# Norm statistics computed at the end of the block ahead, and a context stage with its rotary product on VectorE

**Profile.** How to read it: one execution, slowest core, us unless ns; L and a number is a source line. 1 busy time by engine, 2 the same in 40 slices (tenths; PEclk the granted TensorE clock), 3 DMA queues, 4 the chain that set the end, 5 groups by cost and what they waited for, 6 DMA issues and landing times. The chain is left out here.

```text
span 2699.6 us, 43627 instructions
## 1 busy us (share of the span) xinstructions
PE 2322.4 (86%) x15622; PEld 1231.7 (46%) x15622; DVE 1824.3 (68%) x2539; ACT 1154.9 (43%) x2422; POOL 1232.7 (46%) x695
## 2 busy tenths in 40 slices
PE   2688899996999889799999598889799999772778
PEld 2354344444555456344445354446344445341444
DVE  5665777764666767777774666657777775458665
ACT  2346445453444433255455244433245455333443
POOL 4350578783000445278788000654268788124410
PEclk9978899997999879799999699979799999885879
DMA  3012000001221011000000122011000000101011
GB/s 70 16 37 74 1 2 1 1 1 40 62 60 41 20 44 62 7 1 2 1 2 1 46 63 58 10 59 61 9 1 1 1 1 1 46 23 25 14 36 47
DMA packets 70410, 71.03 MB, mean 26 GB/s; under 512 B 34134, under 2 KB 51634, under 8 KB 69782
## 3 DMA queue, kind: packets, MB, share of 16 engines
q1 hardware_dynamic: 70238, 68.73, 8.9%
HBM read 65.86 MB, written 2.69 MB: 25 GB/s over the span
## 5 line engine op out<-in xcount | busy, mean ns | idle before, releaser
L1324 ACT ACTIVATE L_xattn_pr<-banks 128x400 f32<-128x400 f32 x1056 | 475.2, 501 | 551.6 <-PE banks L1236 542.0
L1353 DVE TENSOR_REDUCE L_xattn_top<-banks 128x4 f32<-128x1928 f32 x210 | 443.1, 2110 | 200.5 <-PE banks L1195 200.5
L1183 POOL TENSOR_TENSOR L_xattn_total_w<-L_xattn_total_w,L_xattn_pr 128x800 f32<-128x800 f32 x288 | 542.7, 1884 | 59.1 <-ACT L_xattn_pr L1324 38.4
L1248 PE MATMUL banks<-L_xattn_pr,kv_tok 128*64 128x400 f32 x2112 | 445.5, 501 | 0.4
L1236 PE MATMUL banks<-L_xattn_q_hh,kv_hl 128*64 128x400 f16 x2112 | 362.8, 340 | 2.8 <-ACT L_xattn_pr L1324 2.8
L1236 PE MATMUL banks<-L_xattn_q_l,kv_h 128*64 128x400 f16 x2112 | 357.6, 335 | 0.0
L414 POOL MEMSET L_attn_v<- 100x4096 f32 x3 | 10.5, 3514 | 482.0 <-POOLq L120 482.0
L1236 PEld LDWEIGHTS banks<-L_xattn_q_hh,kv_hl 128*64 128x64 f16 x2112 | 117.4, 108 | 237.9 <-ACT L_xattn_pr L1324 145.2
L1630 PE MATMUL banks<-L_ffn_src_h,L_ffn_gu_h 128*128 128x400 f16 x584 | 197.5, 338 | 14.5 <-DVE L_ffn_src_l L1779 14.4
L1630 PE MATMUL banks<-L_ffn_src_l,L_ffn_gu_h 128*128 128x400 f16 x584 | 197.2, 338 | 0.0
L1630 PE MATMUL banks<-L_ffn_src_h,L_ffn_gu_l 128*128 128x400 f16 x584 | 197.1, 337 | 0.0
(11 more groups left out here) (277 smaller groups left out, 4492.2 us busy)
## 6 DMA issues: line engine op xcount, KB each, us to landing
L_ffn_gu<-in_L_ffn_gu SPq DMA_DIRECT2D x73, 256.0 KB, 2.6
L_xattn_raw<-in_L_xattn_raw SPq DMA_DIRECT2D x32, 384.0 KB, 2.9
L_ffn_dn<-in_L_ffn_dn SPq DMA_DIRECT2D x65, 128.0 KB, 2.0
L_xattn_raw<-in_L_xattn_raw SPq DMA_DIRECT2D x16, 288.0 KB, 2.7
L_xattn_rkr<-in_L_xattn_rkr SPq DMA_DIRECT2D x48, 64.0 KB, 3.0
ctx_raw<-in_ctx SPq DMA_DIRECT2D x8, 352.0 KB
L_xattn_kct<-in_L_xattn_kct SPq DMA_DIRECT2D x16, 96.0 KB, 2.7
L_attn_wo<-in_L_attn_wo SPq DMA_DIRECT2D x4, 256.0 KB, 4.2
```

Of the source, the lines that this page charges most:

```text
L1183: pool.tensor_tensor(to, to, weights_of(LT * v + t), ALU.add).then_inc(sums, 1)
L1248: ins = pe.matmul(k.banks[DL * c:DL * (c + 1), PV, 0:NT], values, weights[:, c * NT:(c + 1) * NT], start=t == 0, stop=t == LT - 1)
L1324: act.activation(weights_of(u)[0:m, c * NT:(c + 1) * NT], k.banks[0:m, c, 0:NT], ACT.Exp)\
L1353: dve.tensor_reduce(top3[:, 4 * p:4 * p + n], k.banks[:, TOPS:TOPS + n, 0:TOP], X, ALU.max)\
```

**Old kernel.**

| what | before |
|---|---|
| time, median of 3 runs | 2699.3 us (2697.12 to 2705.83) |
| time of the profiled execution | 2701.35 us |
| its span | 2699.6 us |
| busy: TensorE, VectorE, ScalarE, GpSimd | 86%, 68%, 43%, 46% |
| mean granted TensorE clock | 0.909 |
| first VectorE instruction of the context block | 15.17 us from the start |
| start of the L0 attention's first projection | 98.47 us |
| roots of the norms (L150) | 12, at 92.95 us to 2590.97 us |

**Task.**

```python
def _layernorm(x, axis=-1, eps=1e-05):
    m = jnp.mean(x, axis=axis, keepdims=True)
    v = jnp.var(x, axis=axis, keepdims=True)
    return (x - m) / jnp.sqrt(v + eps)
...
        kv_rope = kv_c * cos[None] + _rotate_half(kv_c) * sin[None]   # the context's rotary product
...
    x = x + _L0_attn_ref(_layernorm(x, axis=-1), L0_attn_Wqkv, L0_attn_Wo)
    x = x + _L0_xattn_ref(_layernorm(x, axis=-1), ctx_512, ...)
    x = x + _L0_ffn_ref(_layernorm(x, axis=-1), ...)
    ...                                                                # twelve such lines
```

**Patch.** The row statistics of a norm are taken by the block in front of it, and its function table is loaded there by ScalarE. In the context stage VectorE does the whole rotary product, two batches ahead of the split, ScalarE makes the second float16 copy, and the clearing of `kv_h1` is divided between VectorE and GpSimd in the setup block.

```diff
 
+    def row_sums(self, dve, b):
+
+
+        dve.bn_stats(self.ln_stats[:, b, :], self.x[:, b, :]).then_inc(self.ln_summed, 1)
+
+    def row_moments(self, dve, b):
+
+
+        dve.wait_ge(self.ln_summed, B * self.ln_calls + b + 1)
+        dve.bn_aggr(self.ln_mv[:, b, :], self.ln_stats[:, b, :]).then_inc(self.ln_var, 1)
+
...
@@ -73,7 +85,7 @@
...
-def setup(k, loads, clear):
+def setup(k, loads, clear, blank):
...
             dve.wait_ge(s_credit, 3)
+            blank(dve, k.sem("ctx_blanked_too"), slice(B // 2 * L, None))
+
+        @block.gpsimd
+        def _(pool):
+            blank(pool, k.sem("ctx_blanked"), slice(0, B // 2 * L))
 
...
@@ -128,11 +145,6 @@
 
         @block.vector
         def _(dve):
-            with dve.Fori(0, B) as b:
-                dve.bn_stats(k.ln_stats[:, b, :], k.x[:, b, :]).then_inc(k.ln_summed, 1)
-            dve.wait_ge(k.ln_summed, sums + B)
-            for b in range(B):
-                dve.bn_aggr(k.ln_mv[:, b, :], k.ln_stats[:, b, :]).then_inc(k.ln_var, 1)
             dve.wait_ge(k.ln_std, n + 1)
             dve.reciprocal(k.ln_rstd[:, :], k.ln_root[:, :]).then_inc(k.ln_recip, 1)
             dve.wait_ge(k.ln_recip, n + 1)
@@ -145,7 +157,6 @@
 
         @block.scalar
         def _(act):
-            act.activation(k.ln_warm[:, n:n + 1], k.eps[0:S, :], ACT.Sqrt)
             act.wait_ge(k.ln_var, B * (n + 1))
             act.activation(k.ln_root[:, :], k.ln_mv[:, :, 1], ACT.Sqrt, bias=k.eps[0:S, :]).then_inc(k.ln_std, 1)
             with act.Fori(0, B // LN_SLOTS) as i:
...
+                act.preload_act_table(ACT.Sqrt)
 
...
+
+                def measure(b):
+                    dve.wait_ge(sem["added"], b + 1)
+                    k.row_sums(dve, b)
+                    k.row_moments(dve, b)
...
                         denominators(s + 2)
                     if s >= 3 and s % 2 == 1:
                         add((s - 3) // 2)
+                    if s >= UNITS - 2:
+                        measure(2 * (s - UNITS + 2))
+                        if s <= UNITS:
+                            measure(2 * (s - UNITS + 2) + 1)
+                measure(B - 1)
...
             sp.dma_start(raw[:, j, 0:LT - 1, :],
...
             dve.memset(raw[:, :, LT - 1, :], 0.0).then_inc(cleared, 1)
-        setup(k, first_loads, clear)
+
+        def blank(eng, made, at):
+            eng.memset(k.kv_h1[0:DL, at], 0.0).then_inc(made, 1)
+            eng.wait_ge(made, 1)
+            eng.memset(k.kv_h1[0:2, at], 1.0).then_inc(made, 1)
+        setup(k, first_loads, clear, blank)
...
 
             @block.gpsimd
             def _(pool):
-                pool.wait_ge(tables, 32)
-
-                def scale(i, j, first):
-                    pool.wait_ge(loaded[j], 32 * i + 32)
-                    if not first:
-                        pool.wait_ge(roped, CTX_SLOTS * i + j - 1)
-                    pool.tensor_tensor(c_part[:, j % 2], raw[:, j], cos[:, :, :], ALU.mult).then_inc(scaled, 1)
-                for j in range(CTX_SLOTS):
-                    scale(0, j, j < 2)
-                with pool.Fori(1, B // CTX_SLOTS) as i:
-                    for j in range(CTX_SLOTS):
-                        scale(i, j, False)
-                pool.memset(k.kv_h1[0:DL, :], 0.0).then_inc(blanked, 1)
-                pool.wait_ge(blanked, 1)
-                pool.memset(k.kv_h1[0:2, :], 1.0).then_inc(blanked, 1)
                 for last in (k.last_hl, k.last_h1, k.last_tok):
                     pool.memset(last[:, :, :], 0.0).then_inc(blanked, 1)
...
@@ -574,32 +586,36 @@
                     dve.wait_ge(loaded[j], 32 * i + 32)
                     dve.tensor_tensor(s_part[:, :, 0:HL], raw[:, j, :, HL:DL], sin[:, :, 0:HL], ALU.mult).then_inc(parts, 1)
                     dve.tensor_tensor(s_part[:, :, HL:DL], raw[:, j, :, 0:HL], sin[:, :, HL:DL], ALU.mult).then_inc(parts, 1)
-                    dve.wait_ge(parts, 2 * b + 2)
-                    dve.wait_ge(scaled, b + 1)
-                    dve.tensor_tensor(k.kv_tok[:, b], c_part[:, j % 2], s_part[:, :, :], ALU.add).then_inc(roped, 1)
+                    dve.tensor_tensor(c_part[:, :, :], raw[:, j], cos[:, :, :], ALU.mult).then_inc(parts, 1)
+                    dve.wait_ge(parts, 3 * b + 3)
+                    dve.tensor_tensor(k.kv_tok[:, b], c_part[:, :, :], s_part[:, :, :], ALU.add).then_inc(roped, 1)
                     dve.wait_ge(roped, b + 1)
 
                 def split(i, j):
                     b = CTX_SLOTS * i + j
+                    k.row_sums(dve, b)
                     dve.wait_ge(high, b + 1)
                     at = bass.ds(b * L, L)
-                    dve.tensor_copy(k.kv_h1[DL:2 * DL, at], k.kv_hl[DL:2 * DL, at])
                     bank = KV_BANKS * (j % 2)
                     got = k.banks[DL:2 * DL, bank:bank + KV_BANKS, :].rearrange("p a c -> p (a c)")[:, 0:L]
                     dve.tensor_tensor(k.kv_hl[DL:2 * DL, at], got, k.kv_hl[DL:2 * DL, at], ALU.subtract).then_inc(low, 1)
                 def slots(i, last):
                     for j in range(CTX_SLOTS):
-                        if j + 1 < CTX_SLOTS:
-                            rope(i, j + 1)
+                        if j + 2 < CTX_SLOTS:
+                            rope(i, j + 2)
                         elif not last:
-                            rope(i + 1, 0)
+                            rope(i + 1, j + 2 - CTX_SLOTS)
                         split(i, j)
                 rope(0, 0)
+                rope(0, 1)
                 with dve.Fori(0, B // CTX_SLOTS - 1) as i:
                     slots(i, False)
                 slots(B // CTX_SLOTS - 1, True)
-
-                dve.wait_ge(blanked, 5)
+                for b in range(B):
+                    k.row_moments(dve, b)
+
+                dve.wait_ge(blanked, 3)
+                dve.wait_ge(second, B)
                 dve.wait_ge(low, B)
                 for last, keys in ((k.last_hl, k.kv_hl), (k.last_h1, k.kv_h1)):
                     dve.tensor_copy(last[:, :, 0:L_LAST],
@@ -621,6 +637,8 @@
                     act.wait_ge(turned, b + 1)
                     got = k.banks[:, KV_BANKS * j:KV_BANKS * (j + 1), :].rearrange("p a c -> p (a c)")[:, 0:L]
                     act.copy(k.kv_hl[:, bass.ds(b * L, L)], got).then_inc(high, 1)
+                    act.wait_ge(high, b + 1)
+                    act.copy(k.kv_h1[DL:2 * DL, bass.ds(b * L, L)], k.kv_hl[0:DL, bass.ds(b * L, L)]).then_inc(second, 1)
                 double(0, 0, True)
                 double(0, 1, True)
                 keep_high(0, 0)
@@ -630,6 +648,7 @@
                     double(i, 1, False)
                     keep_high(i, 0)
...
+                act.preload_act_table(ACT.Sqrt)
 
...
+
+                def measure(b):
+                    dve.wait_ge(sem["added"], b + 1)
+                    k.row_sums(dve, b)
+                    k.row_moments(dve, b)
...
                         if s == 13:
                             add_output(b - 1)
+                        if s == OUTPUT + 4:
+                            measure(b - 1)
                     if s == 9:
...
                     normalize(last, slice(c * NT // CHUNKS, (c + 1) * NT // CHUNKS))
                 add_output(B - 1)
+                measure(B - 1)
...
                                    scale=f.sc_d[:, c:c + 1] if scales else OUT_SCALE).then_inc(s["out"], 1)
+            if normed_next:
+                act.preload_act_table(ACT.Sqrt)
...
@@ -1786,6 +1816,14 @@
                 dve.wait_ge(s["turned"], b + 1)
                 dve.tensor_tensor(k.x[:, b, :], k.x[:, b, :], k.banks[0:S, 4 + b % 4, 0:D], ALU.add)\
                    .then_inc(s["added"], 1)
+                if normed_next and b >= 1:
+                    dve.wait_ge(s["added"], b)
+                    k.row_sums(dve, b - 1)
+            if normed_next:
+                dve.wait_ge(s["added"], B)
+                k.row_sums(dve, B - 1)
+                for b in range(B):
+                    k.row_moments(dve, b)
     k.clear("ffn")
...
+                act.preload_act_table(ACT.Sqrt)
 
...
                         attend(b)
+                    if b >= B:
+                        measure(2 * (b - B))
+                        measure(2 * (b - B) + 1)
                     if b >= 3:
                         add(b - 3)
+                measure(B - 2)
+                measure(B - 1)
```

More of the change, by code:

```diff
@@ L118, in layer_norm @@
     k.ln_calls += 1
-    sums, norm, tr, cp = B * n, B * n, LN_SLOTS + B * n, LN_SLOTS + B * n
+    norm, tr, cp = B * n, LN_SLOTS + B * n, LN_SLOTS + B * n
     with nc.Block() as block:
@@ L512, in context @@
         cos, sin = sb("cos", [P, LT, DL]), sb("sin", [P, LT, DL])
-        c_part, s_part = sb("c_part", [P, 2, LT, DL]), sb("s_part", [P, LT, DL])
+        c_part, s_part = sb("c_part", [P, LT, DL]), sb("s_part", [P, LT, DL])
         twice = sb("twice", [P, 2, LT, 2, DL])
@@ L517, in context @@
         doubled, turned = k.sem("ctx_doubled"), k.sem("ctx_turned")
```

(12 more changed lines are left out.)

**Estimate beforehand.** TensorE was taken to wait on a cross-engine chain in the context stage and on VectorE's statistics in twelve norms; savings of 26 and 38 us gave 64, or 2635 us, and a 3 us allowance made it 2638, range 2622 to 2656.

**Outcome.** The kernel now needs 2.5% less time.

The changed kernel takes 2631.35 us (median of 4 runs, 2628.74 to 2635.13), the kernel before 2698.38 us beside it: ratio 0.9753, 95% interval 0.9733 to 0.9773, 67 us by the medians. The profiled execution took 2628.74 us and its span is 2626.8 us.

What follows compares the result with a forecast made beforehand.

Steps and rivals of the forecast that it cites:

- context: start of the last copies: Context stage: rotating two batches ahead lets the last copies begin near 61 us instead of 86.93, saving about 26 us.
- first norm, last copies to root: First norm: all 4.9 us saved, 4.6 from first statistic to root plus 0.3 of entry.
- norm behind a context attention (3): Norms behind the three context attentions: one batch's statistics stay, about 0.65 us, so each saves 4.2 us.
- norm behind a self-attention (4): Norms behind the four self-attentions: two batches' statistics stay, so each saves 3.6 us.
- norm behind the feature attention: Norm behind the feature attention: two batches' statistics stay, so it saves 3.6 us.
- norm behind a feed-forward (3): Norms behind the three feed-forwards: row sums lengthen the additions by 3.4 us, aggregates add 0.65; each saves 0.9 us.
- given back to late weights and a lower clock: Whole kernel: 3 us taken off the gain for weights landing late and a possibly lower granted TensorE clock.
- The context's bound: Context stage: with rotation two ahead, VectorE's own work binds at 5.1 us a batch, 41 us for eight.
- The context's tail: End of the context stage: about 5 us beyond the eight batches' 41 us before the last copies begin.
- The feed-forwards: Last additions of the three feed-forwards: row sums lengthen the eight, 2.73 us before, by 3.4 us.
- The reserve of 3 us: Whole kernel: allowance for late weights and a lower TensorE clock, raising the forecast from 2635 to 2638 us.
- The strongest way to the other side: Long matmul stages: a granted clock lower by 2.5% cancels the gain, leaving 2705 us; slower by over 0.3% given 0.02.

**Why the prediction was right, and where its terms were off.**

The forecast was 2638 us, in a range of 2622 to 2656; 2631.35 us were measured. The cause of the 67 us is that two kinds of pause went away which no other engine's work had covered: in the context stage a chain through four engines and float16 copies that stood behind GpSimd's clearing (the new context stage alone saves 32 us), and in the norms the row statistics, which now run mostly inside waits of the block ahead (the new norms alone save 34 us). Both mechanisms were as forecast. The sizes that missed all erred to the same side, a gain put too small, so no error made up for another. Term by term, read from the two traces:

| step | said | read |
|---|---|---|
| context: start of the last copies | 26 us earlier | 28.7 (86.93 to 58.19) |
| first norm, last copies to root | 4.9 | 4.95 (6.02 to 1.07) |
| norm behind a context attention (3) | 4.2 each | 4.2 (5.22 to 0.98) |
| norm behind a self-attention (4) | 3.6 each | 3.8 (5.23 to 1.39, L0) |
| norm behind the feature attention | 3.6 | 4.0 (11.14 to 7.13) |
| norm behind a feed-forward (3) | 0.9 each | 1.8 (7.98 to 6.20, L0) |
| given back to late weights and a lower clock | 3 in all | 0.5 to one late load; 1.35 to load issues, for another reason |

The readings sum to 28.7 + 4.95 + 12.7 + 15.4 + 4.0 + 5.3 - 1.35 - 0.5 = 69.2 us. The measured interval is 61 to 72, and the two profiled executions differ by 72.8.

**The context's bound, right.** The prediction said that with the rotation two ahead VectorE's own 5.1 us a batch bind. The trace after shows 5.08 us and no idle time. With the rotary product (rotation) put back to one batch ahead and nothing else changed, a batch takes 7.5 us again and the kernel 2646.98 us, 15.6 more. In the trace the last copies begin 15.95 us later, so with the other edits in place this order of two calls is the larger part of the context's 28.7 us. Moving only the clearing took the kernel before from 2696.35 to 2685.55 us, the smaller part: the last copies begin 11.8 us earlier. Between that kernel and the one with the rotation put back they begin at 75.17 and 74.14 us. These two differ in who makes the cosine product (VectorE now) and the second float16 copy (ScalarE now) and in the norm's row sums and aggregates, so the change of engines is worth only 1 to 1.6 us by itself. It lengthens the chain's period (7.15 to 7.5 us) and shortens the start, where the first sine product took 2.11 us beside GpSimd's product and takes 0.51 alone. Whether two batches ahead would do as well with the product left on GpSimd was not tried.

**The context's tail, too long.** The prediction allowed 5 us beyond the eight batches' 41. From the first work at 15.03 us to 58.19 it was 43.2, so about 2. Behind the last rotation VectorE waited only 0.27 and 1.55 us for ScalarE's high copies, and 0.6 us went to the aggregates (mean and variance of each row out of its sums). This is the missing 2.7 us.

**The feed-forwards, half of their gain missed.** The prediction let each batch's row sums lengthen its addition by their full 0.43 us, which makes 0.77 us a pair; the trace shows 0.66, since each instruction starts about 0.1 us before the one ahead ends.

**The reserve of 3 us, right in a small part.** It stood for late weights and a lower TensorE clock. Of the twelve norms one is now followed by a matmul that waits for a late load, in front of the feature attention: 0.5 us. The clock took nothing, as the next paragraph shows. The larger loss, 1.35 us, was one that the prediction did not name, the issuing: in front of the L0 context attention SyncE needs 6.3 us for twelve loads, which the longer norm had covered, and the next block starts only behind them.

**The strongest way to the other side**, that a lower granted clock in the matmul stages pays the gain back, did not come. (The prediction put it at 2.5% and 2705 us; 2.5% of 2638 us makes 2704, which is more than the gain.) From 5 to 6 us into the L0 attention, the first stage behind the first norm, to the end, the mean granted clock was 0.90 before and 0.92 after, in one profile each. In the last 15 to 17 us of the L0 attention it was 0.75 before and 1.00 after. Stretch, its length, busy time of each engine, granted clock, DMA share and GB/s, before and then after:

```profile
160.00:177.00 17.00, 14.85 (x144) 8.85 (x132) 8.15 (x14) 6.63 (x13) 5.76 (x4) 0.75 0.00 1
103.60:2699.60 2596.00, 2291.23 (x15503) 1207.41 (x15502) 1766.31 (x2465) 1126.76 (x2393) 1192.19 (x677) 0.90 0.09 25
```

```profile
127.00:142.00 15.00, 11.31 (x136) 6.78 (x132) 11.63 (x29) 7.57 (x14) 5.61 (x4) 1.00 0.01 1
71.00:2626.80 2555.80, 2280.76 (x15502) 1200.52 (x15500) 1758.61 (x2465) 1122.25 (x2382) 1191.29 (x677) 0.92 0.09 26
```

The clock in that last stretch is probably why this attention's interval shrank by 5.9 us with only 3.8 from the norm: with only the clearing moved, the attention's code is that of before, no lower clock is granted in its last stretch, and from its first projection to its last addition it took 75.3 us against 78.5. This too is one profile each.

**A step the prediction left unsaid** is the load of ScalarE's function table for the square root. Before, this load of 1.28 us ran beside the statistics and was free (in the first norm 88.01 to 89.29 us, with the statistics until 92.92). With the statistics gone it would have stood in front of every root: without the loads placed in the block ahead the changed kernel takes 2643.88 us, 12.5 more by the medians. The gains in the table are those of both edits together. The Trainium skill, ScalarE: Activation LUTs, section "What ACT_TABLE_LOAD costs", gives about 1283 ns for the load; the trace agrees with 1.28 us.

**What to carry to other kernels.**

Where engines pass a tile around in a ring, write down the ring's period next to each engine's own work per tile: the gap is what starting the first stage one tile earlier can return, 2.4 us a tile here. Where all engines meet at the end of a block, work moved out of it is worth only the time by which the block's last engine ends earlier, so look for what that work had hidden (here a table load of 1.28 us and 6.3 us of load issues) and move that too. Bulk clearing belongs beside the first loads, where both engines idle, and not beside VectorE's copies. Before a clock reading is believed, compare the durations of equal matmuls in the two stretches.

**What the runs showed of the hardware that was not expected.**

VectorE's float16 copy (64 x 1444, SBUF to SBUF) stands still beside a GpSimd memset and is not merely slowed. In the kernel before, the memset runs from 54.84 to 64.63 us and the copy from 55.91 to 65.03; the next memset ends at 74.77 and the copy beside it at 75.16. So each copy ends 0.4 us behind the memset, and undisturbed it takes 0.53 us in all. The subtraction that reads PSUM took 1.65 us beside the second memset and 1.66 elsewhere. The Trainium skill, SBUF — State Buffer, section "SBUF: two separate sides", calls the port pair of VectorE and GpSimd an exclusive lock, held for the whole instruction; the trace agrees, to within 0.4 us of the memset's end.

VectorE's own memset is not held up: the one of 128 x 400 words in the setup takes 0.39 us with GpSimd idle (before) and 0.39 beside GpSimd's memset (after). A memset's time follows the elements per row and not the rows: on GpSimd 4.90 us for 64 x 5776 and 4.90 for 2 x 5776. On VectorE zeros went out as 32-bit words (2.50 us) and the ones as float16 (2 x 5868, 4.95 us), twice the time for a thirty-second of the rows.

The granted clock of a stretch can read 1.00 where TensorE ran at its lower level. For the context stage (15 to 88 us before, 15 to 59 us after) the profile gives these (busy time of each engine, then the granted clock, DMA share and GB/s), before and then after:

```profile
15.00:88.00 73.00, 22.85 (x96) 19.09 (x96) 50.08 (x45) 23.25 (x17) 36.77 (x13) 1.00 0.11 24
```

```profile
15.00:59.00 44.00, 21.83 (x96) 18.34 (x96) 40.96 (x61) 35.73 (x26) 1.41 (x3) 0.63 0.18 40
```

That looks as if the clock had gone down with the change. The durations say otherwise. The same transposes, in 15 to 88 us before, and then after in 27 to 59 us (granted 0.50) and in 23.3 to 26.5 us (granted 1.00); shapes, count, busy us and mean ns:

```profile
L643 PE MATMUL banks<-ident,ctx_twice 128*128 128x128 f32 x88 | 20.9, 425 | 60.4 <-ACT ctx_twice L616 60.4
```

```profile
L662 PE MATMUL banks<-ident,ctx_twice 128*128 128x128 f32 x66 | 15.6, 424 | 13.0 <-DVE kv_hl L601 10.5 <-ACT ctx_twice L632 2.5
L662 PE MATMUL banks<-ident,ctx_twice 128*128 128x128 f32 x9 | 1.2, 284 | 0.0
```

A transpose takes 424 ns at the lower level (1.2 GHz) and 284 ns at the higher (2.4 GHz), and before the change the mean is 425 and none of the 88 takes under 418. The first projections of the L0 attention agree: before, eight matmuls take 864 ns each from 98.4 to 103.4 us, where the reading is also 1.00, and 499 ns from 103.6 on. The trace of the kernel before holds no clock entry ahead of 103.6 us (the one after none ahead of 23.2), and a stretch without an entry reads as 1.00. So TensorE was at its lower level in the context stage before as well, the clock did not fall with the change, and the mean of 0.909 before is too high. The stage was not bound by it: after the change the batches follow VectorE's pace of 5.08 us.
